# A four-layer graph network on one core: edge features summed in the last six units of the scan, a 64 by 50 histogram, and a joined end

### What is the reference?

```python
# layer 0 needs the degree of each node; layers as below
def _L1(x, edge_index):                       # Mobius sums over the edges of a node, in order
    messages = mobius_add(x[src], -x[dst])
    def body(out, em):
        m, idx = em
        return out.at[idx].set(mobius_add(out[idx], m)), None
    total, _ = scan(body, zeros, (messages, dst))
    ...
def _L3(x, edge_attr, edge_index, W1, b1, W2, b2):
    agg = segment_sum(edge_attr, dst)         # edge features, summed per node
    h = relu(concat([x, agg], -1) @ W1 + b1)
    return h @ W2 + b2
x = _layernorm(x + _L0(x, src, dst))
x = _layernorm(x + _L1(x, edge_index))
x = _layernorm(x + _L2(x, edge_index, edge_type, ...))
x = _layernorm(x + _L3(x, edge_attr, edge_index, W1, b1, W2, b2))
```

### What does the change do?

It has four parts. The histogram splits a destination into its low six bits (64 wide) and the rest (50 wide), and two small products put the two halves together. In the scan, the edge features are fetched, widened and summed from the unit `skipped` on, which is the number of units less six and is worked out on the chip from the degrees, so that they run in the last six units with the lone ones among them; the 25th tile comes after all units. The norms after the second, third and fourth layer let ACT square and sum the rows, each tile by itself, where DVE multiplied and reduced them. The end is joined: the norm after the third layer runs inside the last layer's stage, group by group, and the last weights are fetched one stage earlier.

```diff
-                hlo = [sb(f"hlo{i}", [125, HIST_COLS, P], BF16, c1) for i in range(2)]
-                hhi = [sb(f"hhi{i}", [125, HIST_COLS, NTILE], BF16, c1) for i in range(2)]
+                hlo = [sb(f"hlo{i}", [125, HIST_COLS, HALF], BF16, c1) for i in range(2)]
+                hhi = [sb(f"hhi{i}", [125, HIST_COLS, 2 * NTILE], BF16, c1) for i in range(2)]
...
+                        dve.tensor_copy(halved[:], count_ps[0:HALF, 0:2 * NTILE]).then_inc(kept_halves, 1)
+                        dve.wait_ge(joined_halves, 1)
+                        dve.tensor_copy(cnt[:], tile_ps[:, 0:NTILE]).then_inc(degrees, 1)
...
+                        for side in range(2):
+                            mm = pe.matmul(tile_ps[HALF * side:HALF * (side + 1), 0:NTILE], ident[0:HALF, 0:HALF],
+                                           halved[:, side:2 * NTILE:2], start=True, stop=True)
...
+            s.link(dve.tensor_scalar(ctl[:, SB:SB + 1], ctl[:, UB + 1:UB + 2], -(NTILE // RB), 0, ALU.add, ALU.max))
...
+        def centre(s, dve, g, A, st, centred):
+            a = A[:, cols(g), :]
+            s.link(dve.tensor_reduce(st[:, g, 0, :], a, AX.X, ALU.add))
+            s.link(dve.tensor_scalar(st[:, g, 0, :], st[:, g, 0, :], 1.0 / D, None, ALU.mult))
+            s.link(dve.tensor_tensor(a, a, wide(st[:, g, 0, :]), ALU.subtract))
+            dve.sem_inc(centred, 1)
+
+        def square_sums(act, g, A, squared, st, small, centred, summed_up, std_out, turn):
+            act.wait_ge(centred, turn + 1)
+            for k in range(G):
+                a = act.activation(squared[:, k, :], A[:, g * G + k, :], ACT.Square, accum_out=st[:, g, 1, k:k + 1])
+            a.then_inc(summed_up, 1)
+            act.wait_ge(summed_up, turn + 1)
+            act.activation(st[:, g, 2, :], st[:, g, 1, :], ACT.Sqrt, scale=1.0 / D, bias=small[:, 0:1]).then_inc(std_out, 1)
+
+        def scale_to(s, dve, g, out, A, st, std_out, turn):
+            dve.wait_ge(std_out, turn + 1)
+            s.link(dve.reciprocal(st[:, g, 3, :], st[:, g, 2, :]))
+            s.link(dve.tensor_tensor(out[:, cols(g), :], A[:, cols(g), :], wide(st[:, g, 3, :]), ALU.mult))
...
-                    if before_lone:
-                        before_lone(turns[0])
                     with eng.Fori(0, lone) as v:
                         body(1, 1, turns[0] + v, None, fb[NGRP] + v, where(turns[0] + v), v, fb[NGRP])
+                    if after_all:
+                        after_all(turns[0] + lone)
...
-                        def attr(t, q):
+                        def attr(t, place, q):
                             for m in range(QT):
                                 at = sp.value_load(block_at[0:1, bass.ds(QT * t + m, 1)], min_val=0, max_val=E - ROOM)
-                                sp.wait_ge(added, QT * t + m + 2)
+                                sp.wait_ge(added, QT * place + (m + 2))
...
-                                if v is None:
-                                    with sp.If(u < HOT_UNITS):
-                                        attr(tile_of(u, q), q)
+                                with sp.If(skipped < u + 1):
+                                    attr(tile_of(u, skipped, q), RB * u + q, q)
...
-                        def widen(t, q):
-                            act.wait_ge(added, QT * t + 1)
+                        def widen(t, place, q):
+                            act.wait_ge(added, QT * place + 1)
                             act.activation(hot32[q % 2][:].unsqueeze(1), hot16[:, bass.ds(t, 1)], ACT.Copy).then_inc(hots_in, 1)
...
-                                if v is None:
-                                    with act.If(u < HOT_UNITS):
-                                        widen(tile_of(u, q), q)
+                                with act.If(skipped < u + 1):
+                                    widen(tile_of(u, skipped, q), RB * u + q, q)
+                            with act.If(u < skipped):
+                                act.sem_inc(added, QT * RB)
...
+                    def features(g):
+                        scale_to(s, dve, g, X, RES, st[0], std_out[0], g)
+                        dve.sem_inc(ready, 1)
+                        s.link(dve.tensor_tensor(RES[:, cols(g), :], X[:, cols(g), :],
+                                                 b2[:].unsqueeze(1).to_broadcast([P, G, D]), ALU.add))
...
+                    centre(s, dve, 0, RES, st[0], centred[0])
+                    centre(s, dve, 1, RES, st[0], centred[0])
+                    features(0)
                     for g in range(NGRP):
+                        if g + 1 < NGRP:
+                            features(g + 1)
+                        if g + 2 < NGRP:
+                            centre(s, dve, g + 2, RES, st[0], centred[0])
                         for t in range(g * G, g * G + G):
-                            s.link(dve.tensor_tensor(RES[:, t, :], X[:, t, :], b2[:], ALU.add))
                             dve.wait_ge(outed, t + 1)
                             s.link(dve.tensor_tensor(RES[:, t, :], RES[:, t, :], y_ps[:, t % 2, 0:D], ALU.add))
                             dve.sem_inc(taken, 1)
-                        normalise(s, dve, g, RES, sq, st, std_in, std_out, g)
-                        dve.sem_inc(normed, 1)
+                        centre(s, dve, g, RES, st[1], centred[1])
+                        if g:
+                            last_norm(g - 1)
+                    last_norm(NGRP - 1)
```

More of the change, by code:

```diff
@@ L28 @@
 HIST_COLS = 25
+HALF = 64
 BLK = 32
@@ L306, in _ @@
                     dve.wait_ge(loaded, 16)
-                    dve.tensor_scalar(dlo[:], dsts[:], P - 1, None, ALU.bitwise_and).then_inc(split, 1)
-                    dve.tensor_scalar(dhi[:], dsts[:], 7, None, ALU.arith_shift_right).then_inc(split, 1)
+                    dve.tensor_scalar(dlo[:], dsts[:], HALF - 1, None, ALU.bitwise_and).then_inc(split, 1)
+                    dve.tensor_scalar(dhi[:], dsts[:], 6, None, ALU.arith_shift_right).then_inc(split, 1)
                     dve.wait_ge(split, 3)
@@ L328, in build_program @@
                 hot_used = [sem(f"hot_used{i}", c1) for i in range(2)]
-                counted, degrees = sem("counted", c1), sem("degrees", c1)
+                counted, degrees, kept_halves, joined_halves = (
+                    sem(n, c1) for n in ("counted", "degrees", "kept_halves", "joined_halves"))
                 halves = sem("halves", c1)
@@ L360, in one_hots @@
                             dve.tensor_tensor(
-                                hlo[b][:], iol[0:125, :].unsqueeze(1).to_broadcast([125, HIST_COLS, P]),
-                                dlof[:, cols].unsqueeze(2).to_broadcast([125, HIST_COLS, P]), ALU.is_equal,
+                                hlo[b][:], iol[0:125, 0:HALF].unsqueeze(1).to_broadcast([125, HIST_COLS, HALF]),
+                                dlof[:, cols].unsqueeze(2).to_broadcast([125, HIST_COLS, HALF]), ALU.is_equal,
                             ).then_inc(hot[b], 1)
                             dve.tensor_tensor(
-                                hhi[b][:], iol[0:125, 0:NTILE].unsqueeze(1).to_broadcast([125, HIST_COLS, NTILE]),
-                                dhif[:, cols].unsqueeze(2).to_broadcast([125, HIST_COLS, NTILE]), ALU.is_equal,
+                                hhi[b][:], iol[0:125, 0:2 * NTILE].unsqueeze(1).to_broadcast([125, HIST_COLS, 2 * NTILE]),
+                                dhif[:, cols].unsqueeze(2).to_broadcast([125, HIST_COLS, 2 * NTILE]), ALU.is_equal,
                             ).then_inc(hot[b], 1)
@@ L397, in _ @@
                         products(0).then_inc(counted, 1)
+                        pe.wait_ge(kept_halves, 1)
+                        for side in range(2):
+                            mm = pe.matmul(tile_ps[HALF * side:HALF * (side + 1), 0:NTILE], ident[0:HALF, 0:HALF],
+                                           halved[:, side:2 * NTILE:2], start=True, stop=True)
+                        mm.then_inc(joined_halves, 1)
             next_stage()
@@ L1350, in build_program, with phases @@
                 assert NTILE % RB == 1
-                def phases(eng, body, before_lone=None):
+                def phases(eng, body, after_all=None):
                     fb = bounds(eng, FB, NGRP + 1, [0, *range(1, NGRP + 1)], unit_hi)
@@ L1373, in phases, with first_with_attr, tile_of, rest_of_attr @@
                             phase(m, turns[m], turns[m - 1])
-                    if before_lone:
-                        before_lone(turns[0])
                     with eng.Fori(0, lone) as v:
                         body(1, 1, turns[0] + v, None, fb[NGRP] + v, where(turns[0] + v), v, fb[NGRP])
+                    if after_all:
+                        after_all(turns[0] + lone)
                     return fb[NGRP] + lone
[L1380 to L1386, removed]
+                def first_with_attr(eng):
+                    return bounds(eng, SB, 1, [0], [unit_hi[1]])[0]
```

(86 more changed lines are left out.)

18 lines of the change are left out of this document (8 added, 10 removed).

### What does the profiler show before the change?

One profiled execution on the slowest core, in us unless ns is written; L12 is line 12 of the kernel. 1 busy time (PEld: TensorE's weight loads), 2 busy tenths in 40 slices (PEclk: granted clock), 3 DMA queues, 4 the chain that ended last, 5 costly groups with the idle time before them and its releaser, 6 DMA issues. The chain is left out here.

```text
span 2586.8 us, 25928 instructions
## 1 busy us (share of the span) xinstructions
PE 871.2 (34%) x4761; PEld 519.6 (20%) x4761; DVE 1680.6 (65%) x5862; ACT 632.7 (24%) x2091; POOL 1305.4 (50%) x1361
## 2 busy tenths in 40 slices
PE   1258888989700110201113411500012422232225
PEld 0123333545400110101012310300011211111114
DVE  7879888455621665747558788644566666766565
ACT  1035555000001443435445421011111111101002
POOL 2001111653047777777777310377577476766603
PEclk9958888999955555555556655955566666666677
DMA  1011111636332242333356610343455557454710
GB/s 41 0 48 64 77 64 67 163 123 194 122 52 68 71 108 71 93 86 89 71 89 109 140 40 25 127 118 105 93 156 156 146 154 134 143 160 134 141 65 26
DMA packets 212896, 254.42 MB, mean 98 GB/s; under 512 B 86865, under 2 KB 172184, under 8 KB 212748
## 3 DMA queue, kind: packets, MB, share of 16 engines
q0 software_dynamic: 45808, 85.38, 16.9%
q1 hardware_dynamic: 141372, 128.19, 16.8%
q10 hardware_dynamic: 25568, 39.33, 4.1%
HBM read 180.81 MB, written 72.01 MB: 98 GB/s over the span
## 5 line engine op out<-in xcount | busy, mean ns | idle before, releaser
L1440 POOL DMA_INDIRECT rank_rows<-m_tab,half_slots x492 | 534.7, 1087 | 231.8 <-issue 178.2
L1285 POOL DMA_INDIRECT pair<-t_tab,slot x492 | 511.0, 1039 | 233.7 <-issue 144.8
L1307 PE MATMUL acc<-wrow,ident 128*128 128x512 f32 x192 | 142.0, 832 | 626.2 <-DVEq L2286 626.2
L746 PE MATMUL sum_ps<-split,adj 128*128 128x384 bf16 x1875 | 342.8, 348 | 29.5 <-DVEq L757 17.1
L1454 PE MATMUL acc<-attr_rows,hot 128*32 128x128 f32 x1000 | 134.8, 379 | 626.5 <-ACT hot L1463 624.1
L1522 DVE TENSOR_TENSOR dot_prod<-rank_rows,X 128x640 f32<-128x640 f32 (+1 forms) x108 | 76.4, 762 | 260.9 <-DMA rank_rows<-m_tab,half_slots 240.6
L1454 PEld LDWEIGHTS acc<-attr_rows,hot 128*32 128x32 f32 x1000 | 110.6, 154 | 650.5 <-ACT hot L1463 630.6
L1476 ACT ACTIVATE dot_prod<-dot_prod 128x128 f32<-128x128 f32 x492 | 144.3, 294 | 380.9 <-DVE dot_prod L1522 380.9
L746 PEld LDWEIGHTS sum_ps<-split,adj 128*128 128x128 bf16 x1875 | 195.0, 104 | 174.3 <-issue 66.6
L1010 DVE TENSOR_SCALAR key_hot<-iota_k,edge_col 128x275 bf16<-128x275 f16 x600 | 182.9, 305 | 0.0
L1485 ACT ACTIVATE O<-O,ab 128x128 f32<-128x128 f32 x492 | 147.5, 387 | 117.7 <-DVEq L1605 117.7
(11 more groups left out here) (379 smaller groups left out, 2184.6 us busy)
## 6 DMA issues: line engine op xcount, KB each, us to landing
adj<-adj_tab SPq DMA_DIRECT2D x42, 800.0 KB, 4.4
attr_rows<-in_edge_attr_dram SPq DMA_DIRECT2D x100, 320.0 KB, 3.7
kept_rows<-keep ACTq DMA_DIRECT2D x50, 640.0 KB
kept<-kept_rows SPq DMA_DIRECT2D x48, 640.0 KB, 4.4
adj_tab<-adj SPq DMA_DIRECT2D x25, 800.0 KB, 3.3
rank_rows<-m_tab,half_slots POOLq DMA_INDIRECT x492
pair<-t_tab,slot POOLq DMA_INDIRECT x492
kept_scores<-small ACTq DMA_DIRECT2D x50, 40.0 KB
```

The lines of the kernel that those rows point to most:

```text
L746: mm = pe.matmul(out, lhs[:, h, :], split[:, h].rearrange("p a d -> p (a d)"), start=h == 0, stop=h == NTILE - 1)
L1285: pool.indirect_dma_start(rows[q][:, k, :], None, table, bass.IndirectOffsetOnAxis(ap=slot[q][:, k:k + 1], axis=0)).then_inc(rows_in[q], 16)
L1307: pe.matmul(acc[:, 0:4 * P].rearrange("p (k d) -> p k d", k=4), ident[:], rows[:, 0:4, 0:D], start=start, stop=False, skip_group_check=True)
L1440: pool.indirect_dma_start(rows[q][:, k, :], None, m_tab, bass.IndirectOffsetOnAxis(ap=slot[q // 2][:, k // G, at_k:at_k + 1], axis=0)).the ...
```

### What were the times without the change?

| | before |
|---|---|
| median of 3 runs | 2589.7 us (2584.97 to 2592.51) |
| profiled execution, its own time | 2588.68 us |
| span of that execution | 2586.8 us |
| DVE busy | 1680.6 us (65%) |
| POOL busy | 1305.4 us (50%) |
| PE / ACT busy | 871.2 us (34%) / 632.7 us (24%) |

### What did the forecast say?

The prediction took each of four stages to be bounded by one engine or one chain and summed them: histogram 16, norm 9 and end 32 us gained, scan 33 us lost, 24 us gained in all: 2566 us, range 2546 to 2587.

### Did it help?

The kernel needs nearly the same time, 0.34% more.

The changed kernel takes 2599.15 us (median of 17 runs, 2594.61 to 2603.65) where the kernel before takes 2589.83 us; the ratio is 1.0034, with a 95% interval of 1.0026 to 1.0041. It is slower, by about 9 us; 24 us of gain were forecast.

What follows compares the result with a forecast made beforehand.

Steps and rivals of the forecast that it cites:

- the end: From 2488.7 us to the last output norm: 55 us in place of 87.5, bounded by DVE's some 46 us; gain 32 us.
- the scan: Scan with the edge features in its last six units: about 33 us lost in all.
- The histogram: Histogram, bounded by DVE: 17 one-hot pairs at 3.25 us in place of 4.28, less one microsecond for joining; gain 16 us.
- 24 in the lone units: Last three units of the scan: each about 27 us in place of 19.2, since ACT waits in order; 24 us lost.
- 12 behind them: After the scan: the last two feature tiles and the copies stand alone, 12 us more.
- 3 gained in front: Scan's 25 tiles paced by POOL's gathers: skipping the feature fetches of three units there returns perhaps 3 us.
- The norm after the second layer: Norm after the second layer: multiply and reduce, 0.82 us each, go from DVE to ACT; gain 9 us.
- The way to the other side: Lone units at 9.5 us a rank lose 57 us, scan 69 with the tail; about 2602 us; slower given 0.08.

### Why was the prediction wrong?

The kernel was forecast to gain 24 us, 2566 us; it lost 9, 2599 us. Two terms of the sum failed, the end by 26 us and the scan by 8, and they make up the difference but for about 2 us. The larger failure is the end's 55 us, which assumed that TensorE and ScalarE would run beneath VectorE's work.

**What made it slower.** The main cause is that the edge features were moved into the last six units of the scan, and the last three of these, the lone units over the single tile of the highest degrees, are too short to hold them. With the features put back alone, and all else of the change kept, the kernel takes 2554.2 us, 0.9883 of the time before. In the trace, the stretch from the first rank of the lone units to the next stage grew from 59.0 to 99.8 us, 40.8 us, and everything else together gained 28 us.

**The histogram** (forecast 16 us, since DVE bounds it with 17 pairs of one-hot rows at 4.28 us that become 3.25). This held. A pair takes 3.27 us, the product that follows starts 16 us earlier, and 14.2 us of it reach the scan's first gather.

**The scan** (forecast 33 us of loss: 24 in the lone units, 12 behind them, 3 gained in front). The direction was right, and so was the main of the mechanism: the features take longer than the lone ranks, and a tail stands alone behind them. All three sizes were off, and so was what sets the features' pace. The loss is 41.4 us. In front of the lone ranks nothing came back (707.1 and 707.7 us from the first gather): there the features had hidden under POOL's gathers. The least, median and longest gather are 950, 955 and 3828 ns before, and 951, 955 and 3833 ns after.

The lone ranks lost 16.2 us (56.6 to 72.8) and not 24: by the kernel's waits the features may lag behind the ranks by two tiles, and what lags is paid later. Behind the ranks the wait grew by 24.6 us (2.3 to 26.9) and not by 12: after the last rank three tiles and three quarters were still to be multiplied, which lasted to 1570.4 us, and the copies of the sums, 3.2 us, come after all of them. The forecast counted a tail of two tiles. Its 6.5 to 7 us a tile was near: 6.6 us from one widening to the next, 7.3 by SyncE's queue.

What sets that pace is not what the forecast said (TensorE's 5.7 us and the refill of single buffers). With a second set of feature buffers 12.6 us of the stretch came back, with a fifth of the bytes fetched 11.1 and with a fifth of the products 7.7. Each ended near the same beat in SyncE's queue, 6.4 to 6.6 us a tile in place of 7.3, and in each SyncE's recorded waits for products were 0.6 to 2.6 us in 83, where the changed kernel has 8.6. By these rows SyncE's own work, about 1.5 us a piece with four pieces a tile and a slot list for every two tiles, is what remains when the others are relieved. An estimate from the rows shows that this fills the stretch: with two sets of buffers 12 tiles are fetched after the first lone rank begins, at 6.55 us each, and 8.2 us pass from the last issue to the next stage; that is 86.8 us, where 87.2 were measured. The tail hangs on the same queue: in the changed kernel the last piece goes out at 1565.9 us, 8.2 us before the next stage begins, and with two sets of buffers at 1550.0, again 8.2 us before. Of the 28 us that stay with two sets, 5.4 are in the lone ranks and 22.7 behind them. That SyncE sets the pace is read from the traces and not isolated: a kernel that takes SyncE's address work away was not tried. The slot lists hang on it too: SyncE sends them in order with the pieces, so POOL's waits for lists in the scan rose from 16.5 to 54.1 us.

The Trainium skill, page "DMA: Bandwidth & Descriptors", section "Anatomy of one DMA — SWDGE (gpsimd) path", gives a transfer a fixed 2.0 us and its bytes at 436 GB/s on top, fitted on transfers that GpSimd issues; here SyncE issues them. An estimate by that page is 2.8 us for a whole piece of 0.33 MB and 2.2 us for one of 64 KB. The traces have a 2.0 us median landing for 64 KB pieces, which is close, and 3.8 us for whole pieces, several of them under way at a time, which is longer than the estimate.

**The norm after the second layer** (forecast 9 us, since multiply and reduce leave DVE). This held: 8.2 us, 63.7 to 55.5, with the squares on ACT under DVE's next centring.

**The end** (forecast 32 us: DVE's 46 us of work with PE and ACT beneath it, 55 us). This is the step that failed most. The end gained 6.0 us in the traces, and with the whole end put back alone the kernel was about 4 us slower, within the noise. The forecast added up DVE's work and took the other engines to run beneath it, but it didn't follow ACT's order. ACT squares the rows of group g+2 right behind the first tile of group g, and there it waits for a centring that DVE does only after it has finished the group before. ACT waits 6.35 us, TensorE 7.65 us, and the tiles and the norms take turns: 14.3 to 16.0 us for each of the first three groups in place of 10.3. With the same squares moved behind the fifth tile, an edit of the order alone, they take 9.3 to 10.7 us, the end 80.5 us in place of 97.2, and the kernel 2577.3 us, 0.9974 of the time before. TensorE's granted clock rose with it, from 0.72 to 1.00, so the gain holds the wait and the clock together. Of the forecast's 32 us the end could so have had 22.7. The 55 us themselves were near: from the first centring to the last norm it takes 56.4 us with that order (2504.7 to 2561.1), against 73.0 in the changed kernel (2510.5 to 2583.5) and 87.6 before.

Two smaller pieces, one in front of those 55 us and one behind, were missed as well. The first centring comes 8.2 us after the third layer's last addition (2502.3 to 2510.5) and before 5.1. It now waits for the weights, and these are hardly early: the stage that fetches them shows no other work in the trace, so their transfers go out only from 2505.6 us on and land 2.3 to 2.9 us after their issue. And since the groups come later and closer together, POOL issues the last ten stores in a row: from the last norm to the end it is 16.0 us, 10.5 before:

```profile
2576.30:2586.80 10.50, 0.00 (x0) 0.00 (x0) 0.00 (x0) 0.00 (x0) 4.87 (x5) 0.50 0.08 28
```

```profile
2583.50:2599.50 16.00, 0.00 (x0) 0.00 (x0) 0.00 (x0) 0.00 (x0) 9.60 (x10) 0.50 0.11 39
```

These are windows of the kernel before and of the changed one, from the last norm to the end of the span; the fifth pair of numbers is POOL, five stores and ten.

**The way to the other side** that the forecast named, 69 us of loss in the scan from slot lists, features and ranks that wait for one another, was the right place and half right in kind: the lists did come late. Its time, 2602 us, lies near the measured 2599 by luck: the scan lost 41 us and not 69, and the end gave 6 us and not 32. It was given 0.08.

### What carries over to other kernels?

Work that hides for nothing under a long stretch (here 24 tiles under 707 us of gathers) should stay there: moved next to a short chain, it costs all of its own length less that of the chain, and its tail too. Before adding up what an engine has left to do, follow the order in which each of the other engines meets its waits; one wait placed four tiles too early put 15 us on this kernel. When three reliefs of different resources give little and the same each time, look at the queue that issues: its busy time stands in no busy row.

### What did the hardware show beyond that?

- SyncE's instructions aren't counted as busy, and still a piece whose address comes from a table goes out each 1.5 us: eight in 10.65 us with full pieces, eight in 10.84 with a fifth of the bytes.
- The feature products, with weights of 128 by 32, gained nothing that shows from the granted clock. Ten records took 1.29 us at 1403 us (40 records in 5.14), where the granted clock was 0.62 on the mean, so partly at the 1.2 and partly at the 2.4 GHz level, and 1.28 us at 1566 us, where it was 1.00, the 2.4 GHz level. The record ends are modelled, so this is a hint only.

```profile
1403.14 5.14 PE L1491 MATMUL acc<-attr_rows,hot 128*32 128x128 f32 x40 [9.17 <-ACT hot L1502]
...
1566.12 1.28 PE L1491 MATMUL acc<-attr_rows,hot 128*32 128x128 f32 x10 [0.45 <-DMA attr_rows<-in_edge_attr_dram]
```

- DVE and POOL slow each other. The one-hot comparison that takes 1.81 us took 7.85 us while POOL subtracted for 7.54 (both in the changed kernel), and a gather of 0.95 us took 3.60 us under DVE's 3.49 us product, here in the kernel before:

```profile
33.62 7.54 POOL L359 TENSOR_TENSOR split<-rest,split 128x3200 bf16<-128x3200 f32 x1 [2.98 <-ACT split L352]
34.98 7.85 DVE L364 TENSOR_TENSOR hlo<-iol,dlof 125x1600 bf16<-125x1600 bf16 x1
```

```profile
869.27 3.49 DVE L1568 TENSOR_TENSOR junk<-rank_rows,O 128x3200 f32<-128x3200 f32 x1
869.99 3.60 POOL L1440 DMA_INDIRECT rank_rows<-m_tab,half_slots  x1 [0.30 <-issue]
```

By the Trainium skill, page "SBUF — State Buffer", section "🔬 SBUF: two separate sides", a DVE instruction with two inputs in SBUF and a GpSimd instruction that reads SBUF contend for a shared port pair, which the one that starts first holds for its whole instruction while the other blocks. The traces agree: the comparison ends 1.7 us after the subtraction, and the gather 0.8 us after the product, each about its own length. That the gather's reading of its slot list is what blocks is not shown.
